# Second layer of a two-layer transformer kernel: order of placements, shared expert, quotients and projection

## The edit

TensorE: the placements of the second layer come ahead of the keys-by-values products. The numerators are made four tiles (one batch) at a time, in banks 0 to 3. The second shared expert is split: its gate part goes behind the numerators of batch 0, its other part behind those of batch 1. The projection is done in pairs of tiles, the first pair ahead of the turning of batch 1, and the light tiles wait for two of the four additions. VectorE: the gate of the first shared expert comes before the ids, the table stands between the two divisions, the second gate behind them; sum and reciprocal are taken for four tiles at once, and a quotient is one 128x256 product instead of two of 128x128. ScalarE copies the tokens of light tile 0 after all four attention copies. Banks are dealt out anew.

```diff
-        SHARED_BANKS = ((0, 7), (1, 2))
+        SHARED_BANKS = ((0, 7), (5, 6))
+        TURN1_BANKS = ((7, 4), (0, 1))
+        WO1_BANKS = (7, 2, 0, 1)
...
@@ ScalarE
             for i in range(2 * CC):
                 b, c = divmod(i, CC)
-                if i == CC:
-                    rows(m1, 0, 0)
                 act.wait_ge(ot1_ps, i + 1)
-                nc.scalar.copy(xT[:, c, b * S:(b + 1) * S], ps[:, 5 + i % 3, :]).then_inc(ot1_sb, 1)
+                nc.scalar.copy(xT[:, c, b * S:(b + 1) * S], ps[:, TURN1_BANKS[b][c], :]).then_inc(ot1_sb, 1)
+            rows(m1, 0, 0)
...
@@ VectorE
             key_features(7)
-            integer_ids(m1)
-            tile_experts(m1)
-            weigh(m1)
-            for b in range(NB):
+            def gate_shared(b):
...
+            def keep_heads(b):
                 dve.wait_ge(kv_ps, b + 1)
...
-            for t in range(NT):
-                dve.wait_ge(nd_ps, t + 1)
...
+            def divide(b):
+                tiles = slice(b * TPS, (b + 1) * TPS)
+                dve.wait_ge(nd_ps, (b + 1) * TPS)
+                made = ps[:, 0:TPS, 0:CC * KVW].rearrange("p t (c n) -> p t c n", c=CC)
+                link(nc.vector.tensor_scalar(den[:, tiles, 0], made[:, :, :, P:KVW], 1e-6, None, ALU.add))
+                link(nc.vector.reciprocal(den[:, tiles, 1], den[:, tiles, 0]))
+                for t in range(TPS):
+                    tt = b * TPS + t
+                    nc.vector.tensor_tensor(att[:, tt, :].rearrange("p (c h d) -> p c h d", c=CC, d=HD),
+                                            made[:, t, :, 0:P].rearrange("p c (h d) -> p c h d", d=HD),
+                                            den[:, tt, 1].unsqueeze(3).to_broadcast([P, CC, P // HD, HD]), ALU.mult
+                                            ).then_inc(nd_read, 1)
+
+            gate_shared(0)
+            integer_ids(m1)
+            weigh(m1)
+            keep_heads(0)
+            keep_heads(1)
+            divide(0)
+            tile_experts(m1)
+            divide(1)
+            gate_shared(1)
...
@@ TensorE
-            shared_expert(0)
+            shared_expert(0, 1)
+            shared_expert(0, 0)
+            place_ids(m1, 0)
+            place_ids(m1, 1)
...
-            place_ids(m1, 0)
-            place_ids(m1, 1)
-            shared_expert(1)
-            pe.wait_ge(sh_sb, NB)
-            for t in range(NT):
...
-                at_least(pe, nd_read, t - 3)
...
+            def numerators(b):
+                pe.wait_ge(kv_sb, 2 * CC * (b + 1))
+                if b == 0:
+                    pe.wait_ge(sh_sb, 1)
+                else:
+                    pe.wait_ge(nd_read, TPS)
...
-            turn_attention(0)
-            pe.wait_ge(m1.ids_ready, 1)
-            light_rows(m1, 0)
-            project_attention(0)
-            turn_attention(1)
-            project_attention(1)
-            pe.wait_ge(wo1_add, NT // 2)
+            numerators(0)
+            shared_expert(1, 1)
+            pe.wait_ge(m1.ids_ready, 1)
+            turn_attention(0)
+            numerators(1)
+            shared_expert(1, 0)
+            project_pair(0)
+            turn_attention(1)
+            light_rows(m1, 0)
+            project_pair(1)
+            project_pair(2)
+            project_pair(3)
+            pe.wait_ge(wo1_add, 2)
```

More of the change, by code:

```diff
@@ L1069, in _ @@
                                             ALU.mult).then_inc(kv_sb, 1)
-            for t in range(NT):
-                dve.wait_ge(nd_ps, t + 1)
[L1073 to L1080, removed]
+            def divide(b):
[19 more added lines that the diff above has]
+            gate_shared(1)
             for i in range(NT // 2):
                 dve.wait_ge(wo1_ps, i + 1)
-                nc.vector.tensor_tensor(acc[:, 2 * i:2 * i + 2, :], ps[:, i, :].rearrange("p (t c) -> p t c", t=2),
+                nc.vector.tensor_tensor(acc[:, 2 * i:2 * i + 2, :], ps[:, WO1_BANKS[i], :].rearrange("p (t c) -> p t c", t=2),
                                         acc[:, 2 * i:2 * i + 2, :], ALU.add).then_inc(wo1_add, 1)
@@ L1381, in _, with shared_expert @@
                     last.then_inc(wo_ps, 1)
-            def shared_expert(b):
+            def shared_expert(b, part):
                 pe.wait_ge(ws_in, 32)
[L1387 to L1390, removed]
+                bank = SHARED_BANKS[b][1 - part]
+                for c in range(CC):
+                    last = mm_(ps[:, bank, :], ws_ug[:, c, part, :], xT[:, c, b * S:(b + 1) * S], start=c == 0, stop=c == CC - 1)
+                last.then_inc(sh_g if part else sh_u, 1)
             transpose_x(1)
@@ L1419, in _ @@
                 last.then_inc(kv_ps, 1)
-            place_ids(m1, 0)
-            place_ids(m1, 1)
-            shared_expert(1)
-            pe.wait_ge(sh_sb, NB)
-            for t in range(NT):
-                b = t // TPS
-                pe.wait_ge(kv_sb, 2 * CC * (b + 1))
-                at_least(pe, nd_read, t - 3)
[L1428 to L1431, removed]
+            def numerators(b):
+                pe.wait_ge(kv_sb, 2 * CC * (b + 1))
+                if b == 0:
+                    pe.wait_ge(sh_sb, 1)
+                else:
+                    pe.wait_ge(nd_read, TPS)
+                for t in range(TPS):
+                    tt = b * TPS + t
+                    for c in range(CC):
+                        last = mm_(ps[:, t, c * KVW:(c + 1) * KVW], qf[:, c, tt * P:(tt + 1) * P], kvd[:, b, c, 0:KVW],
+                                   start=True, stop=True)
+                    last.then_inc(nd_ps, 1)
             def turn_attention(b):
@@ L1436, in turn_attention, with project_pair @@
                 for c in range(CC):
-                    i = CC * b + c
-                    if i == 3:
-                        pe.wait_ge(ot1_sb, 1)
                     for t in range(TPS):
-                        last = nc.tensor.transpose(ps[:, 5 + i % 3, t * P:(t + 1) * P], att[:, b * TPS + t, c * P:(c + 1) * P],
-                                                   ident[:])
+                        last = nc.tensor.transpose(ps[:, TURN1_BANKS[b][c], t * P:(t + 1) * P],
+                                                   att[:, b * TPS + t, c * P:(c + 1) * P], ident[:])
                     last.then_inc(ot1_ps, 1)
-            def project_attention(b):
+            def project_pair(i):
+                b = 2 * i // TPS
                 pe.wait_ge(ot1_sb, CC * (b + 1))
-                pe.wait_ge(nd_read, TPS * (b + 1) + 2 * (1 - b))
-                for t in range(b * TPS, (b + 1) * TPS):
-                    at = ps[:, t // 2, (t % 2) * D:(t % 2 + 1) * D]
+                pe.wait_ge(sh_sb, b + 1)
+                for t in (2 * i, 2 * i + 1):
+                    at = ps[:, WO1_BANKS[i], (t % 2) * D:(t % 2 + 1) * D]
                     for c in range(CC):
@@ L1453, in project_attention @@
                     last = mm_(at, shT[:, t * P:(t + 1) * P], ws_d[:], start=False, stop=True)
-                    if t % 2:
-                        last.then_inc(wo1_ps, 1)
+                last.then_inc(wo1_ps, 1)
+            numerators(0)
+            shared_expert(1, 1)
+            pe.wait_ge(m1.ids_ready, 1)
             turn_attention(0)
-            pe.wait_ge(m1.ids_ready, 1)
+            numerators(1)
+            shared_expert(1, 0)
+            project_pair(0)
+            turn_attention(1)
             light_rows(m1, 0)
-            project_attention(0)
-            turn_attention(1)
-            project_attention(1)
-            pe.wait_ge(wo1_add, NT // 2)
+            project_pair(1)
+            project_pair(2)
+            project_pair(3)
+            pe.wait_ge(wo1_add, 2)
             pe.wait_ge(m1.w_loaded, 32)
```

## What the kernel has to compute

```python
# attention of layer 2: linear, 16 heads of 16
q = elu(x @ Wq.T) + 1;  k = elu(x @ Wk.T) + 1;  v = x @ Wv.T
kv = einsum('bhtd,bhte->bhde', k, v)
z = 1.0 / (einsum('bhtd,bhd->bht', q, k.sum(axis=2)) + 1e-06)
out = einsum('bhtd,bhde,bht->bhte', q, kv, z)      # numerators by kv, times z
attn = out @ Wo.T
# experts of layer 2: 8 experts of 128, 2 chosen per token, and one shared expert
y = sum over the 2 chosen experts of weight * (silu(x @ w1.T) * (x @ w3.T)) @ w2.T
z = silu(x @ ws1.T) * (x @ ws3.T) @ ws2.T
x = x_in + attn + y + z
```

## The kernel as it stood

| | before |
|---|---|
| time, median of 3 runs (lowest to highest) | 538.6 us (536.98 to 543.08) |
| time of the profiled execution | 539.4 us |
| its span | 537.7 us |
| mean granted clock of TensorE | 0.952 |
| busy: TensorE | 472.1 us (88%) |
| busy: VectorE | 290.6 us (54%) |
| busy: ScalarE | 184.2 us (34%) |
| busy: GpSimd | 146.1 us (27%) |
| first matmuls of the light tiles begin at | 480.3 us |

### One profiled run, no edit

How to read it: one execution, slowest core, us unless ns; L and a number is a source line. 1 busy time by engine, 2 the same in 40 slices (tenths; PEclk the granted TensorE clock), 3 DMA queues, 4 the chain that set the end, 5 groups by cost and what they waited for, 6 DMA issues and landing times.

```text
span 537.7 us, 7915 instructions
## 1 busy us (share of the span) xinstructions
PE 472.1 (88%) x2275; PEld 313.5 (58%) x2275; DVE 290.6 (54%) x936; ACT 184.2 (34%) x424; POOL 146.1 (27%) x163
## 2 busy tenths in 40 slices
PE   1983999999999999999999999999766998889960
PEld 1351666666666666666666666666355345768840
DVE  8694455445545545545455454433499465725545
ACT  3650222233334343343343343343530561124420
POOL 5003232332222323222223232111000002755550
PEclk9995999999999999999999999999858999899995
DMA  8887774424334144324134111100535401341226
GB/s 238 279 182 138 186 264 151 143 87 131 117 135 144 40 138 137 102 83 136 44 139 143 37 41 34 30 23 21 207 117 186 157 0 30 108 89 68 80 79 235
DMA packets 24871, 63.19 MB, mean 118 GB/s; under 512 B 5120, under 2 KB 11648, under 8 KB 24768
## 3 DMA queue, kind: packets, MB, share of 16 engines
q1 hardware_dynamic: 17632, 44.07, 26.8%
q0 software_dynamic: 6720, 18.36, 11.3%
q10 hardware_dynamic: 480, 0.26, 0.2%
HBM read 45.51 MB, written 12.98 MB: 109 GB/s over the span
## 4 chain that ended last, share of the span: by engine, by line
PE 80%; DVE 13%; DMA 3%; issue 2%; ACT 1%; POOL 0%; SPq 0%; POOLq 0%; DVEq 0%; ACTq 0%
PE ps L1281 27%; PE ps L1301 15%; PE ps L1292 4%; PE ps L1164 4%; PE ps L1353 4%; PE ps L1320 4%; PE ps L1341 3%; PE ps L1406 3%; DVE acc L939 2%; PE ps L1268 2%; PE ps L1178 2%; PE ps L1452 1%; PE ps L1111 1%; DMA xg<-m0x,m0ids 1%; PE ps L1398 1%
## 5 line engine op out<-in xcount | busy, mean ns | idle before, releaser
L1281 PE MATMUL ps<-m0wug,xgT 128*128 x376 | 160.3, 549 | 0.7 <-ACT xgT L597 0.7
L989 DVE CUSTOM_DVE_ANT_0 xT<-ps,mask_qk 128x128 f32<-128x128 f32 (+3 forms) x128 | 62.3, 487 | 85.4 <-PE ps L1320 85.4
L567 POOL DMA_INDIRECT m0y<-vf,m0dest x47 | 49.3, 1049 | 183.5 <-DVE vf L982 183.5
L704 ACT ACTIVATE pT<-ps 128x512 f32<-128x512 f32 (+3 forms) x128 | 56.0, 443 | 121.8 <-PE ps L1341 121.7
L1301 PE MATMUL ps<-m0wd,hT 112*128 x376 | 90.1, 382 | 0.0
L1281 PEld LDWEIGHTS ps<-m0wug,xgT 128*128 128x128 f32 x376 | 66.3, 193 | 40.2 <-issue 39.5
L1301 PEld LDWEIGHTS ps<-m0wd,hT 112*128 112x128 f32 x376 | 68.9, 190 | 13.5 <-issue 5.1
L553 POOL DMA_INDIRECT xg<-m0x,m0ids x47 | 45.6, 969 | 91.7 <-PE ps L1268 56.7
L682 ACT COPY hT<-ps 112x512 f32<-112x512 f32 x47 | 27.5, 586 | 51.2 <-PE ps L1292 50.6
L982 DVE COPY vf<-ps 128x256 f32<-128x256 f32 x47 | 20.0, 425 | 44.2 <-PE ps L1301 44.2
L553 POOL DMA_INDIRECT later<-m1x,m1ids x23 | 21.8, 948 | 80.4 <-DVE m1ids L907 73.7
(11 more groups left out here) (245 smaller groups left out, 642.0 us busy)
## 6 DMA issues: line engine op xcount, KB each, us to landing
m0wug<-in_wug SPq DMA_DIRECT2D x16, 896.0 KB, 4.8
m0wd<-in_wd SPq DMA_DIRECT2D x16, 448.0 KB, 6.2
m0wug<-m0y SPq DMA_DIRECT2D x8, 512.0 KB, 3.7
qa<-q_parts SPq DMA_DIRECT2D x24, 128.0 KB, 3.3
m0wug<-in_wug SPq DMA_DIRECT2D x1, 2048.0 KB, 9.8
pT<-m1y SPq DMA_DIRECT2D x8, 256.0 KB, 4.5
acc<-in_x SPq DMA_DIRECT2D x2, 512.0 KB, 4.0
qa<-kup SPq DMA_DIRECT2D x2, 512.0 KB, 6.5
```

What stands on the lines that cost most here:

```text
L567: pool.indirect_dma_start(out=m.y_dram, out_offset=bass.IndirectOffsetOnAxis(ap=m.dest[:, n:n + 1], axis=0), in_=ysb[:, n % YBUF, :], in_o ...
L704: nc.scalar.activation(pT[:, kb % 2, j, kb * P:S], ps[:, 1 + n % 2, kb * P:S], ACT.Exp).then_inc(p_sb, 1)
L989: nc.vector.tensor_tensor_reduce(xT[:, 0, 0:L], ps[:, 0, 0:L], mask_qk[:, S - L:S], 1.0, NEG, ALU.add, ALU.max, rowmax[:, g, i:i + 1]).the ...
L1281: last = mm_(ps[:, bank, 0:m.H], xgT[:, t % 2, c, :], m.wug[:, bass.ds(slot, 1), c, part, :].rearrange("p a n -> p (a n)"), start=c == 0, ...
```

## Forecast, written ahead of the run

TensorE was taken to set the second layer's pace; removable waits 4.0 + 2.1 + 1.2 + 1.5 = 8.8 us, less 0.5 to 0.8, net about 8, 538.6 to 530.6. Predicted 530.8 us, 8 times in 10 between 528.5 and 533.8.

## Measured

The edit saved 1.6% of the run time.

| | before | after |
|---|---|---|
| median | 540.09 us (536.98 to 543.08) | 531.43 us (530.86 to 533.83, 4 runs) |
| ratio of after to before, 95% interval | | 0.9839 [0.9803, 0.9876] |
| span of the profiled execution | 537.7 us | 530.2 us |
| mean granted clock | 0.952 | 0.956 |
| stage: first matmul of the first shared expert to the first expert matmul of the light tiles | 37.22 us (443.23 to 480.45) | 28.51 us (444.25 to 472.76) |

The stage is read from the chain that ended last in each trace. It became 8.71 us shorter. Ahead of it the profiled execution after the change was 1.02 us later than the one before (444.25 against 443.23), behind it the rest took 57.44 us against 57.25, which together give the 7.5 us between the spans. The medians differ by 8.7 us; the one before was 538.6 us from three runs and is 540.09 from four.

What follows compares the result with a forecast made beforehand.

Steps and rivals of the forecast that it cites:

- 4.0 us of idle: Ahead of the second layer's numerators: TensorE's 4.0 us idle while VectorE finishes placements, expert table and both shared-expert gates can go.
- 2.1 on the numerators: The 32 numerator matmuls, 5.8 us at mean granted clock 0.71 against 3.7 at full clock, can lose 2.1 us.
- 1.2 and 1.5 of later waits: TensorE's waits for the turned attention copies (1.2 us) and the last addition into the residual (1.5 us) can go.
- the wait for the first division: New TensorE wait for all four tiles of the first division, partly hidden by gate matmuls; gives back 0.5 to 0.8 us.
- 4 x 0.42 = 1.68: First division on VectorE: each 128x256 product priced at 0.42 us; four with sum and reciprocal about 2.3 us.
- The way to a slower kernel that the prediction named: Division's wait halves the clock through 16 us up to the light tiles: 16 us back, near 547 us; held unlikely.
- light tiles begin 8 us sooner: Light tiles behind the changed stage, paced by TensorE at about 1.66 us each, should just begin 8 us earlier.
- 3.4 had been forecast: Gather ids come about 3.4 us earlier, so the 23 gathers end about 3 us earlier and hold nothing up.

## Afterwards

### Why the prediction was nearly right

**The main cause.** The time fell from 540.1 to 531.4 us because TensorE no longer stands still or is held back between the keys-by-values products and the light tiles: that stage went from 37.2 to 28.5 us. The largest part is the line of VectorE work ahead of the numerators. With the placements put back behind the keys-by-values products and the expert table back ahead of the routing weights, and all else as changed, TensorE waited 4.9 us ahead of the numerators, its granted clock fell to 0.50 for 6.0 us of work, and the stage took 35.6 us: 7.1 of the 8.7 us were gone, and the kernel took 538.75 us against 539.28 for the kernel before on the same chip. All the rest of the change is worth 1.6 us as long as these two are missing. The 7.1 us are not the two moves' share in a sum, since the parts hide one another: each of the smaller parts is worth its own price only while the others are there.

**The sum.** The prediction took away 4.0 us of idle, 2.1 on the numerators, 1.2 and 1.5 of later waits, gave 0.5 to 0.8 back to the wait for the first division, and came to 8 us and 530.8 us. Measured were 8.7 us in the stage and 531.4 us in the median. The 8 us were counted down from 538.6 us, the median of three runs; from 540.09, the median of four, they would have led to 532.1, as far off on the other side. The idle went whole (4.00 to 0), the division's wait came as priced (0.73 us), and the waits for the copies and the last addition went. Under the right price of the division lie two wrong ones that cancel: four products take 1.41 us and not 4 x 0.42 = 1.68, sum and reciprocal 0.84 and not the 0.6 left for them. And in the 4.0 us of idle VectorE did the routing weights, both gates and the first kept blocks; the ids and the table, which the prediction also put there, end at 454.5 us, just ahead of it, and count because they hold up the rest of VectorE's work. What the sum lacked is that the first matmuls behind a wait are slower: 1.13 us for four where those in a full row take 0.86, and 0.41 for two transposes against 0.22. Three such places went and one came, 0.54 + 0.19 - 0.19 = 0.54 us.

**The step that missed: why the numerators took 5.8 us.** The prediction put 2.1 us of their 5.8 beside the granted clock of 0.71, as if the clock were the one cause; the quotients, each of which must free a bank, do not stand in its sum. The size was right (2.13 us), the cause only one of two. With the placements alone moved ahead in the kernel before, TensorE waited only 0.85 us, the granted clock was 1.00 from 450 to 470 us, and the 32 matmuls still took 5.28 us: from the sixth tile on, each waited for a quotient that VectorE gave every 0.90 us. So with this hand-over in place a full clock is worth 0.58 us, because all that is behind the first quotient follows VectorE's pace. Without it the clock counts in full: four tiles in one go, 16 matmuls, took 3.99 us at 0.50 and 1.87 at 1.00. To take away the hand-over and leave the clock low would by estimate have been worth about 0.4 us: in the 3.3 us that the low clock lasted, 13 matmuls at 3.99/16 us each, then 19 at 1.87/16, 5.5 us together against 5.86. Each cause hides the other, and the 2.13 us cannot be divided between them. The change took both away, by the shorter wait and by four tiles in one go with other work behind them, so the forecast number held by luck: in a change that had only kept the clock up, the 2.1 us would have been 0.6.

**Where the clock does cost.** It fell to 0.50 in the waits of 4.0 us (kernel before: 0.50 from 458.5 to 460 us) and 4.9 us, and stayed at 1.00 through waits of 0.85, 0.94, 1.24 and 2.45 us. At 0.50, 16 numerators took 3.99 us and at 1.00 1.87; with the four gate matmuls behind them the low clock cost 3.2 us after the wait of 4.9. This is read from one profiled execution of each kernel, and the others differ in their mean granted clock (0.940 to 0.957 over ten runs of the kernel with the wait of 4.9 us), so whether it falls every time is not shown. The Trainium skill, "TensorE: Matmul & The Clock Gate", section "What's actually happening", says that the clock has only two ratios, half and full; the stretches here agree, with 0.50 and 1.00 wherever a window lies wholly at one of them, and 0.54, 0.63 or 0.83 only in windows with a turn inside. The way to a slower kernel that the prediction named, a clock that falls in the division's wait and stays low, did not come: the wait was 0.73 us, and even one of 2.45 us left the clock alone.

**What the other parts are worth, each undone alone in the changed kernel.** The second shared expert put whole ahead of the numerators: 2.9 us longer, of them 0.94 us wait for its gate, and 2.45 instead of 0.73 us for the first division. The light tiles made to wait for all four additions: 1.7 us. The table alone put back: 1.5 us, although it takes 2.6, because VectorE's kept head blocks of keys by values had time to spare ahead of the numerators. The quotients tile by tile again: 0.2 us. The projection in pairs, to which the account of the two traces gives the 1.77 us of waits for the attention copies, was not undone alone, so its worth is not shown by a run. So the most visible rewrite of VectorE code in the diff, one division for four tiles with wider products, is hardly part of the gain; TensorE's order, into which it fits, is.

**Gathers and the tail.** The prediction let the light tiles begin 8 us sooner with nothing lost behind them. It held: from the first expert matmul to the end the trace shows 57.44 us after and 57.25 before. The ids came 2.55 us earlier (448.83 against 451.38), 3.57 counted from the start of the stage where 3.4 had been forecast, and the last gather ended at 477.79 us, 5.0 us into the light tiles, against 480.34 before.

### What to carry to other kernels

Before you put a slow row of matmuls down to the clock, ask what else would hold it at full clock. Here each tile also waited for a bank that VectorE freed every 0.9 us, and a full clock alone gave 0.58 of the 2.13 us; where two causes cover the same time, undoing one shows little of what both are worth. List what an engine does ahead of the one result that the busiest engine waits for, and move behind it all that this result does not need (here the table and the second gate), with independent matmuls put into the waits that are left. Count a wait as more than its idle time: the first matmuls behind it cost 0.2 to 0.3 us more, and a long one (4.0 and 4.9 us here) also costs the clock.

### What the runs showed of the hardware that was not expected

- A reciprocal grows steeply with its width: 128x16 took 253 ns, 128x64 took 553 ns, so four tiles in one save 0.46 us (4 x 0.253 less 0.553), not three quarters. A product of 128x256 in a row of four took 415 ns by itself and 1.41 us for the four, so a sum over a row should use 0.33 to 0.35 us each. The Trainium skill, "VectorE: DVE Perf Modes", section "The TRN2 errata", gives (N + 151) / 0.96 ns for a float32 addition of two tensors. That is 691 ns at 512 columns, where the additions here, with one operand in PSUM, took 691; an estimate by it for the products of 256 columns is 424 ns, and they took 415.
- After the wait of 4.9 us the granted clock came back only behind 6.0 us of work at 0.50 (455.48 to about 461.5 us), so the four gate matmuls behind the numerators, 1.72 us at full clock, took 2.77 us. After the wait of 4.0 us in the kernel before it came back behind 3.3 us of work (458.57 to about 461.8).
